# A tanh RNN and an LSTM in one loop: forget gate by tanh, waits of TensorE by place, x1 copied by GpSimd, o's products by k

### What does this kernel compute?

```python
def step(prev_h, xw):                       # layer 0
    next_h = jnp.tanh(prev_h @ Wh + xw)     # xw = x @ Wx + b
x = x + layer0(x)

def step(carry, xz_t):                      # layer 1, c0 = 0
    prev_h, prev_c = carry
    z = xz_t + prev_h @ Wh                  # xz = x @ Wx + b, 1024 wide
    ai, af, ao, ag = jnp.split(z, 4, axis=1)
    i, f, o = sigmoid(ai), sigmoid(af), sigmoid(ao)
    g = jnp.tanh(ag)
    next_c = f * prev_c + i * g
    next_h = o * jnp.tanh(next_c)
x = x + layer1(x)
```

### What does the change do?

The forget gate becomes u = tanh(a/2). VectorE makes (1 + u) c in one operation and the factor of that place in the running sum goes from 1.0 to 0.5, so that the sum holds c itself and tanh(c) loses its scale. The running sum's waits change places: the one on f c is now ahead, and the one on i g is last, on the instruction. TensorE waits for h on a semaphore for each of the four places of a group, counted in fours, so that the loop's own register serves in every wait; the RNN's h is waited for ahead of o's products, and the wait for the next input moves to ScalarE. The copy of x1 for TensorE is made by GpSimd and not by a DMA. o's products go half 0 of h for both blocks, then half 1. tanh(c) of half 1 is put in PSUM, and VectorE makes h of half 1 ahead of the put of o's input sums.

```diff
-        tanh_c = [psum("tanh_c0")[:, 0:BATCH], sbuf("tanh_c1", [128, BATCH])[:]]
+        tanh_c = [psum("tanh_c0")[:, 0:BATCH], gate_acc[:, OUT1, 64:64 + BATCH]]
...
+        def wait_rnn_h(engine, s):
+            if s < LEAD:
+                engine.wait_ge(rnn_h_ready, s + 1)
+            else:
+                engine.wait_ge(rnn_h_next[s % PHASES], (s - LEAD) // PHASES * PHASES + PHASES)
...
-            def load_x1_mm(g):
-                sp.wait_ge(x_acc_ready, g)
-                sp.wait_ge(x1_ready, min((g + 1) * PHASES, T))
-                sp.dma_start(x1_mm[:], x1[:, g % RING]).then_inc(x1_mm_loaded, 16)
...
+            def fill_x1_mm(g):
+                pool.wait_ge(x1_ready, min(g * PHASES + PHASES, T))
+                pool.wait_ge(x_acc_ready, g)
+                nc.gpsimd.tensor_copy(x1_mm[:], x1[:, g % RING]).then_inc(x1_mm_ready, PHASES)
...
+                if s >= LEAD - 1 and p == PHASES - 1:
+                    act.wait_ge(x_mm_loaded, 16 * ((s + 1 - LEAD) // PHASES + 1))
...
-                nc.scalar.activation(forget[:], gate(FORGET), SIGMOID, scale=2 * SUM_SCALE).then_inc(f_ready, 1)
+                nc.scalar.activation(forget[:], gate(FORGET), TANH, scale=SUM_SCALE).then_inc(f_ready, 1)
...
-                nc.scalar.activation(tanh_c[k], new_c[k], TANH, scale=0.5).then_inc(tanh_c_ready[k], 1)
+                nc.scalar.activation(tanh_c[k], new_c[k], TANH).then_inc(tanh_c_ready[k], 1)
...
-            nc.vector.memset(rows[:, :, FACTORS, :, KEEP], 1.0).then_inc(c_zeroed, 1)
+            nc.vector.memset(rows[:, :, FACTORS, :, KEEP], 0.5).then_inc(c_zeroed, 1)
...
             def put_o(t):
-                dve.wait_ge(o_ready, t)
...
-                nc.vector.tensor_tensor(rows[:, :, ADDENDS, :, KEEP], forget[:], sums_c[:, :, :, TERMS - 1], ALU.mult) \
-                    .then_inc(fc_ready, 1)
+                nc.vector.scalar_tensor_tensor(out=rows[:, :, ADDENDS, :, KEEP], in0=forget[:], scalar=1.0,
+                                               in1=sums_c[:, :, :, TERMS - 1],
+                                               op0=ALU.add, op1=ALU.mult).then_inc(fc_ready, 1)
             def make_c(k, t):
-                dve.wait_ge(ig_ready[k], t + 1)
                 if k == 0:
                     dve.wait_ge(fc_ready, t + 1)
+                dve.wait_ge(ig_ready[k], t + 1)
...
                 make_h(0, t)
+                make_h(1, t)
                 if t + 1 < T:
                     put_o(t + 1)
-                make_h(1, t)
                 rnn_turn(t + LEAD)
...
             def lstm_step(n, p):
-                pe.wait_ge(lstm_h_ready[0], n)
+                pe.wait_ge(lstm_h_ready[0][p], n)
...
-                pe.wait_ge(lstm_h_ready[1], n)
+                pe.wait_ge(lstm_h_ready[1][p], n)
...
+                pe.wait_ge(rnn_h_next[p], n)
                 for half in range(HALVES):
                     lstm_product(p, 0, OUT0 + half, 0)
+                for half in range(HALVES):
                     lstm_product(p, 1, OUT0 + half, 0).then_inc(o_sums_ready[half], 1)
-            def group(first):
+            def group(n):
                 for p in range(PHASES):
-                    n = first + p if p > 0 else first
                     lstm_step(n, p)
-                    if p == 0:
-                        pe.wait_ge(x_mm_loaded, n * (16 // PHASES) + (16 - 16 // PHASES))
-                    rnn_step(n + (LEAD - 1), p + LEAD, x_mm[:] if p == 0 else None)
+                    rnn_step(p + LEAD, x_mm[:] if p == 0 else None)
                     if p == 1:
-                        pe.wait_ge(x1_mm_loaded, first * (16 // PHASES) + (16 - 16 // PHASES))
+                        pe.wait_ge(x1_mm_ready, n)
                         lstm_input(x1_mm[:], 0)
```

More of the change, by code:

```diff
@@ L40, in two_layer_program @@
     TANH = mybir.ActivationFunctionType.Tanh
-    SIGMOID = mybir.ActivationFunctionType.Sigmoid
     COPY = mybir.ActivationFunctionType.Copy
@@ L110, in two_layer_program @@
         x_mm_loaded = sem("x_mm_loaded")
-        x1_mm_loaded = sem("x1_mm_loaded")
         slot_free = [sem(f"slot_free{r}") for r in range(RING)]
@@ L127, in two_layer_program @@
         rnn_h_ready = sem("rnn_h_ready")
+        rnn_h_next = [sem(f"rnn_h_next{p}") for p in range(PHASES)]
         x1_ready = sem("x1_ready")
+        x1_mm_ready = sem("x1_mm_ready")
         x_acc_ready = sem("x_acc_ready")
@@ L138, in two_layer_program @@
         o_sums_ready = sems("o_sums_ready")
-        o_ready = sem("o_ready")
         f_ready = sem("f_ready")
@@ L144, in two_layer_program @@
         tanh_c_ready = sems("tanh_c_ready")
-        lstm_h_ready = sems("lstm_h_ready")
+        lstm_h_ready = [[sem(f"lstm_h_ready{k}_{p}") for p in range(PHASES)] for k in range(HALVES)]
         y_ready = sem("y_ready")
@@ L154, in ring, with signal_rnn_h, wait_lstm_h @@
             return s // PHASES % RING
+        def wait_rnn_h(engine, s):
[3 more added lines that the diff above has]
+                engine.wait_ge(rnn_h_next[s % PHASES], (s - LEAD) // PHASES * PHASES + PHASES)
+        def signal_rnn_h(instruction, s):
+            if s < LEAD:
+                instruction.then_inc(rnn_h_ready, 1)
+            else:
+                instruction.then_inc(rnn_h_next[s % PHASES], PHASES)
+        def wait_lstm_h(engine, k, t):
+            engine.wait_ge(lstm_h_ready[k][t % PHASES], t // PHASES * PHASES + PHASES)
         block = ctx.enter_context(nc.Block())
@@ L191, in _ @@
                     store(g - 1)
-                load_x1_mm(g + 1)
                 load_x_mm(g + RING + 1)
@@ L197, in _ @@
                 sp.wait_ge(slot_free[r], 16 + 16 * GROUPS // RING)
-            sp.wait_ge(x1_mm_loaded, 16 * GROUPS)
             sp.wait_ge(x_mm_loaded, 16 * (GROUPS + 1))
@@ L209, in add_x1 @@
                     pool.wait_ge(x_acc_ready, 1)
-                if p == 0 and g > RING:
-                    pool.wait_ge(x1_mm_loaded, 16 * (g - RING))
                 if g >= RING:
                     pool.wait_ge(y_ready, s - RING * PHASES + 1)
-                pool.wait_ge(rnn_h_ready, s + 2)
+                wait_rnn_h(pool, s + 1)
                 nc.gpsimd.tensor_tensor(x1[:, ring(s), :, cols(p)], x_down[:, g, :, cols(p)],
                                         rnn_h[:, (s + 1) % PHASES, :, cols(p + 1)], ALU.add).then_inc(x1_ready, 1)
+            def fill_x1_mm(g):
+                pool.wait_ge(x1_ready, min(g * PHASES + PHASES, T))
+                pool.wait_ge(x_acc_ready, g)
+                nc.gpsimd.tensor_copy(x1_mm[:], x1[:, g % RING]).then_inc(x1_mm_ready, PHASES)
             pool.wait_ge(x_loaded, 16)
@@ L226, in _ @@
                 add_x1(s)
+                if s >= PHASES and s % PHASES == PHASES - 1:
+                    fill_x1_mm(s // PHASES)
+            fill_x1_mm(GROUPS)
         @block.scalar
@@ L235, in _ @@
             act.wait_ge(idle_zeroed, 1)
-            nc.scalar.activation(forget[:, 0], idle[:, 0:BATCH], SIGMOID)
+            nc.scalar.activation(forget[:, 0], idle[:, 0:BATCH], TANH)
             act.wait_ge(cond_loaded, 16)
@@ L248, in rnn_tanh @@
                     act.wait_ge(x1_ready, min(s - PHASES + 1, T))
+                if s >= LEAD - 1 and p == PHASES - 1:
+                    act.wait_ge(x_mm_loaded, 16 * ((s + 1 - LEAD) // PHASES + 1))
                 z = rnn_z.rearrange("q (k c) -> q k c", c=LANES)[:, :, cols(p)]
                 if s >= LEAD:
-                    nc.scalar.activation(rnn_h[:, (s + 1) % PHASES, :, cols(p + 1)], z, TANH).then_inc(rnn_h_ready, 1)
+                    signal_rnn_h(nc.scalar.activation(rnn_h[:, (s + 1) % PHASES, :, cols(p + 1)], z, TANH), s + 1)
                 else:
@@ L255, in rnn_tanh @@
                                                     bias=rnn_b[:, k:k + 1])
-                    last.then_inc(rnn_h_ready, 1)
+                    signal_rnn_h(last, s + 1)
             def gate(bank):
@@ L285, in _ @@
                 c_tanh(0, t)
-                out_tanh(1, t).then_inc(o_ready, 1)
+                out_tanh(1, t)
                 c_tanh(1, t)
@@ L307, in _ @@
                 nc.vector.tensor_scalar(lstm_h[:, 0, k], cond_down[:, k], 2.0, None, ALU.mult) \
-                    .then_inc(lstm_h_ready[k], 1)
+                    .then_inc(lstm_h_ready[k][0], PHASES)
             def rnn_turn(s):
@@ L312, in rnn_turn @@
                 if s > 0:
-                    dve.wait_ge(rnn_h_ready, s + 1)
+                    wait_rnn_h(dve, s)
                 nc.vector.transpose(rnn_z, rnn_acc[:, 0:F]).then_inc(rnn_z_turned, 1)
@@ L374, in make_h @@
                 nc.vector.scalar_tensor_tensor(out=lstm_h[:, (t + 1) % RING, k], in0=tanh_o[:, k], scalar=1.0, in1=tanh_c[k],
-                                               op0=ALU.add, op1=ALU.mult).then_inc(lstm_h_ready[k], 1)
+                                               op0=ALU.add, op1=ALU.mult) \
+                    .then_inc(lstm_h_ready[k][(t + 1) % PHASES], PHASES)
             def make_y(t):
```

(13 more changed lines are left out.)

### Where does the old version spend its time?

How to read it: one execution, slowest core, us unless ns; L and a number is a source line. 1 busy time by engine, 2 the same in 40 slices (tenths; PEclk the granted TensorE clock), 3 DMA queues, 4 the chain that set the end, 5 groups by cost and what they waited for, 6 DMA issues and landing times.

```text
span 509.7 us, 86259 instructions
## 1 busy us (share of the span) xinstructions
PE 479.8 (94%) x39384; PEld 413.9 (81%) x39384; DVE 377.6 (74%) x2670; ACT 344.7 (68%) x2067; POOL 57.8 (11%) x261
## 2 busy tenths in 40 slices
PE   7489999999999999999999999999999999999997
PEld 3378888888888888888888888888888888888886
DVE  4247777777777777777777777777777777777776
ACT  3236777777767777776777777777767776776776
POOL 1001111111111111111111111111111110111110
PEclk9759999999999999999999999999999999999999
DMA  8200000000000000000000000000000000000000
GB/s 290 94 10 11 16 14 12 16 15 11 14 17 10 14 16 16 9 17 16 11 14 17 14 11 17 17 10 15 16 12 13 17 14 11 16 16 9 16 16 11
DMA packets 29322, 11.60 MB, mean 23 GB/s; under 512 B 28368, under 2 KB 28624, under 8 KB 28880
## 3 DMA queue, kind: packets, MB, share of 16 engines
q1 hardware_dynamic: 28824, 11.06, 8.1%
q10 hardware_dynamic: 440, 0.01, 0.1%
HBM read 6.86 MB, written 2.10 MB: 18 GB/s over the span
## 4 chain that ended last, share of the span: by engine, by line
PE 78%; DVE 12%; issue 4%; ACT 3%; DMA 1%; DVEq 0%; ACTq 0%
PE gate_acc L491 52%; PE rnn_acc L452 15%; PE x_acc L452 11%; DVE sums_c L367 5%; DVE rows L360 3%; ACT forget L263 3%; DVE gate_acc L337 2%; DVE lstm_h L374 2%; DMA lstm_b<-lstm_b_dram 1%; DVE rnn_turned L314 1%; ACT rnn_h L254 0%; DVEq L366 0%; ACT rnn_h L251 0%; ACT tanh_c L275 0%; ACTq L232 0%
## 5 line engine op out<-in xcount | busy, mean ns | idle before, releaser
L491 PEld LDWEIGHTS gate_acc<-lstm_h,lstm_wh 128*32 128x32 f32 x32768 | 321.9, 110 | 77.2 <-DVE lstm_h L374 66.0
L491 PE MATMUL gate_acc<-lstm_h,lstm_wh 128*32 128x8 f32 x32768 | 344.5, 179 | 22.6 <-DVE lstm_h L374 14.6
L367 DVE TENSOR_TENSOR_SCAN sums_c<-rows 128x32 f32<-128x32 f32 x512 | 113.2, 221 | 30.6 <-ACT rows L267 3.1
L337 DVE TENSOR_TENSOR gate_acc<-x_sums,lstm_b 128x16 f32<-128x16 f32 (+1 forms) x768 | 133.2, 174 | 2.6 <-ACT tanh_o L271 2.1
L251 ACT ACTIVATE rnn_h<-rnn_turned 128x16 f32<-128x16 f32 x256 | 55.6, 217 | 107.7 <-DVE rnn_turned L314 107.7
L267 ACT ACTIVATE rows<-gate_acc 128x16 f32<-128x16 f32 x512 | 103.1, 201 | 29.1 <-PE gate_acc L491 4.1
L452 PE MATMUL rnn_acc<-rnn_wh,rnn_h 128*8 128x64 f32 (+3 forms) x4224 | 112.8, 224 | 3.3 <-ACT rnn_h L254 3.2
L360 DVE TENSOR_TENSOR rows<-forget,sums_c 128x16 f32<-128x16 f32 x256 | 52.7, 206 | 84.5 <-ACT forget L263 78.2
L217 POOL TENSOR_TENSOR x<-x_down,rnn_h 128x16 f32<-128x16 f32 x256 | 57.3, 224 | 435.0 <-DVE y_down L382 206.4
L275 ACT ACTIVATE tanh_c<-sums_c 128x8 f32<-128x8 f32 x512 | 103.6, 202 | 2.2 <-DVE sums_c L367 1.5
L271 ACT ACTIVATE tanh_o<-gate_acc 128x8 f32<-128x8 f32 x512 | 86.8, 170 | 2.2 <-PE gate_acc L491 2.1
(11 more groups left out here) (33 smaller groups left out, 32.1 us busy)
## 6 DMA issues: line engine op xcount, KB each, us to landing
x_mm<-x_dram SPq DMA_DIRECT2D x65, 32.0 KB, 1.7
x_mm<-x SPq DMA_DIRECT2D x64, 32.0 KB, 1.8
y_dram<-y_down SPq DMA_DIRECT2D x64, 32.0 KB
x_down<-x_dram SPq DMA_DIRECT2D x1, 1888.0 KB, 8.3
lstm_wx<-lstm_wx_dram SPq DMA_DIRECT2D x1, 1024.0 KB, 6.5
lstm_wh<-lstm_wh_dram SPq DMA_DIRECT2D x1, 1024.0 KB, 8.7
rnn_wx<-rnn_wx_dram SPq DMA_DIRECT2D x1, 256.0 KB, 3.1
rnn_wh<-rnn_wh_dram SPq DMA_DIRECT2D x1, 256.0 KB, 3.3
```

The costliest lines, as they stand in the source:

```text
L337: return nc.vector.tensor_tensor(gate_acc[:, banks, 0:blocks * BATCH] .rearrange("q b (n c) -> q b n c", c=BATCH), part[:, :, :, cols(t)], ...
L367: nc.vector.tensor_tensor_scan(sums_c[:, k].rearrange("q c n -> q (c n)"), rows[:, k, ADDENDS].rearrange("q c n -> q (c n)"), rows[:, k, F ...
L491: last = nc.tensor.matmul(gate_acc[LANES * j:LANES * j + LANES, b, BATCH * i:BATCH * i + BATCH], lstm_wh[:, k, j, LANES * n:LANES * n + LA ...
```

### How long did it take before?

| | |
|---|---|
| time, median of 3 (lowest to highest) | 509.83 us (508.48 to 510.65) |
| profiled execution: its own time, its span | 511.5 us, 509.7 us |
| mean granted TensorE clock | 0.98 |
| busy: TensorE products, weight loads | 479.8 us (94%), 413.9 us (81%) |
| busy: VectorE, ScalarE, GpSimd | 377.6 us (74%), 344.7 us (68%), 57.8 us (11%) |
| chain that ended last | PE 78%, DVE 12%, issue 4%, ACT 3%, DMA 1% |

### Did it help?

The edit cost 3.6% of the run time.

The changed kernel takes 528.71 us (median, 528.12 to 529.04) against 510.24 us for the kernel before on the same chip: a ratio of 1.036, 95% interval 1.033 to 1.040. That is 18.5 us more, slower, and above the range of 493 to 516 us.

The account below looks back on a forecast made before the run. The prediction took the round trip of h through one LSTM step as the bound; 0.04 and 0.02 us gained, half lost, left 0.02 to 0.03 us in each of 256 steps, about 6 us: 504 us, range 493 to 516.

Parts of the forecast that it names:

- The loop is bound by the round trip of h: Whole loop: h's path through one LSTM step sets its length; a shorter path shortens it if TensorE can follow.
- Semaphores by place, the copy by GpSimd and f by tanh lie beside the path: nothing: Three parts of the change held to lie off the path from h to h, counted as no gain or loss.
- With the last wait on the instruction itself I take 0.04 us off: Start of the running sum on VectorE: claimed 0.04 us earlier in each step, through the changed order of its waits.
- The put of o's sums behind h of half 1: VectorE, 0.18 us put moved behind h of half 1: h maybe 0.08 us earlier, counted as 0.02 us gained.
- o of half 0 becomes the last input of each step: Strongest slower case: o's order delays tanh(c) and h 0.08 us, less 0.04 saved; 10 us more, 520 us; slower overall 0.29.
- I expect that half of the gain of 0.06 us is lost: Per step: half of 0.06 us lost to o's later tanh or TensorE without slack, leaving 0.02 to 0.03 us.
- A TensorE without slack in steps with input products: TensorE in steps with input products: named as one of two possible causes of losing half the 0.06 us gain.

### Why was the prediction wrong?

The main cause. The change made the signal of each LSTM h add four to a semaphore and not one. In the program as built such an instruction carries no wait; the wait for tanh(c) becomes an instruction of VectorE's own ahead of it. Then h starts 0.10 us after tanh(c) has ended, where it was 0.03 us. This stands on the round trip of h, so the common step goes from 1.85 to 1.92 us. With the counts alone put back to one, the kernel took 506.91 us and not 528.71; with the counts of four alone put into the kernel before, it took 532.88 us and not 510.24. With counts by one and only h's wait put apart by a second, long-met wait, it took 527.79 us: nearly the whole slowdown, with no adding of four at h.

The sum closes in the two traces, which differ by 16.6 us (526.3 against 509.7; the medians of all runs differ by 18.5). Of the 249 steps behind the first six, those under 2 us average 1.917 us against 1.861 us before, which makes 13.9 us; the average gains less than the common step because one step in four took 1.90 us before. Steps of over 2 us, 24 against 9, add 6.3 against 2.4 us above that average, 3.9 us more. That is 17.8 us, less 1.1 us by which the first six steps were shorter: 16.7 us.

What makes the long steps is not settled. They go with the longer list on VectorE: 18 to 25 of them in the kernels with about 4092 instructions there, 7 to 12 in those with 3579, and the instruction queue moved 56 to 57 packets against 52. They stand at fixed places: in the changed kernel, and in it with o's products put back half by half, the same 24 steps are long. No run tried this by itself.

Point by point:

- "The loop is bound by the round trip of h": right. In the kernel before, the changed one and six variants f follows the h of the step before by 0.85 us, and the step changed by what h lost or won.
- "Semaphores by place, the copy by GpSimd and f by tanh lie beside the path: nothing": the first of these three terms is the step that failed. No reason was given for the nothing. Counted in fours the semaphores cost 21.8 us, and on VectorE, which signals them with each h, not on TensorE, which waits on them.
- "With the last wait on the instruction itself I take 0.04 us off" the running sum: half of it came, 0.02 us (medians 0.515 and 0.495 us after the start of f), and the reason was the wrong way round. In the program as built the first wait written is the one carried and the other stands apart: before, i g is carried and f c apart; after, f c is carried and i g apart. In the traces the sum starts 0.10 us after the end of the one whose wait is apart: after f c (0.41 us from the start of f) before, after i g (0.39 us) in the change. The prediction had i g end later than f c, by halving 0.49 us; the first i g takes 0.20 us and ends earlier. No run changed this order alone.
- The put of o's sums behind h of half 1, counted as 0.02 us: nothing. h of half 1 follows h of half 0 by 0.20 us where it was 0.25, but f still follows h of half 0 by 0.85 us.
- "o of half 0 becomes the last input of each step", 520 us: the mechanism is there and was over-priced. o's tanh starts 0.07 us later, but tanh(c) only 0.03. It can begin 0.07 us behind the start of o's tanh, before that has ended; in the kernel before it began 0.13 us behind, so half of the delay had room. Putting the order back gave 6.4 us with the counts by four and 3.7 us with counts by one. It alone makes nothing slower: with o by k and counts by one the kernel is 0.7% faster than before.
- "I expect that half of the gain of 0.06 us is lost": the half was right, the gain was not. With the counts by one and o's old order the rest of the change gives 7.0 us (503.24 against 510.24), 0.03 us in a step and not 0.06, and the sum's 0.02 us is most of it. o's new order takes 3.7 us of that. So without the counts in fours the change gains 3.3 us (506.91), and not the 6 us of the forecast.
- "A TensorE without slack in steps with input products": not seen. From h of half 0 to the next f it is 0.85 to 0.87 us in each of the four places of a group, whatever products a step has. The kernel before does have three steps of 1.85 us and one of 1.90, but in that one it is f c on VectorE that takes 0.25 us and not 0.19, beside an operation of GpSimd. With counts by one and o's products half by half there are three of 1.82 us and one of 1.88: the one in which GpSimd copies x1, where the sum beside the copy takes 0.28 us and not 0.22. So the copy, too, is not quite nothing there.

Rows of the kernel before, then of the one with counts by one and o's products half by half:

```profile
307.89 0.22 POOL L217 TENSOR_TENSOR x<-x_down,rnn_h 128x16 f32<-128x16 f32 x1 [1.72 <-DMA x_mm<-x]
307.90 0.25 DVE L360 TENSOR_TENSOR rows<-forget,sums_c 128x16 f32<-128x16 f32 x1 [0.37 <-ACT forget L263]
```

```profile
307.67 0.24 POOL L232 COPY x_mm<-x 128x64 f32<-128x64 f32 x1
307.70 0.28 DVE L388 TENSOR_TENSOR_SCAN sums_c<-rows 128x32 f32<-128x32 f32 x1
```

Why these operations are longer is not shown: in the changed kernel the copy lies beside the sum as well, which takes 0.22 us there.

The chain of the changed kernel names the RNN's turn and tanh with 18% of the span. That misleads: with the wait of that tanh put apart, the tanh came 0.06 us later after its turn and the step stayed 1.85 us; the kernel took 508.40 us against 506.91. f begins behind that tanh on ScalarE by order alone: when that tanh came later, f followed it by 0.14 us and not by 0.21, and began no later for it.

The Trainium skill's page "Trainium Kernel Development and Optimization", Key Constraints, says that compute semaphores must be incremented by 1; the changed kernel runs with increments of 4, and pays 0.07 us for each h through the wait that this puts apart. Its page "Perfetto Trace Analysis", Identifying Dependency Chains, says that separate semaphore instructions may be put ahead of an instruction that waits on several engines. Here they also stand ahead of instructions with a single wait, because of what they add. The same page, under Per-engine timelines, has an instruction of VectorE sit decoded in a wait queue, while behind a sequencer-only instruction the next one has still to be fetched and decoded. If the wait alone is such an instruction, which the profile's name for it (DVEq) suggests, the 0.10 against 0.03 us agree with that order.

### What carries over to other kernels?

Where a signal stands on the path that bounds a loop, keep its increment at one and its waits at one, and look in the trace for waits that stand alone ahead of it; each costs little, and the loop pays it in every round. If a loop register has to serve in a wait, let the loop count in ones (rounds) rather than the semaphore in fours: the same freedom on the waiting engine, and here 21.8 us less. A semaphore change must be priced on the engine that signals as well as on the one that waits.

### What did the runs show of the hardware?

A wait that stands alone ahead of a VectorE operation delayed it by 0.07 us against the same wait carried by the operation (0.10 against 0.03 us from the end of what it waits for); on ScalarE it was 0.06 us (0.34 against 0.28 us from the start of the turn to the tanh). Adding four itself was not seen to cost anything: 527.79 us with adds of one and the wait apart, 528.71 us with adds of four, which have the RNN's wait apart as well. GpSimd's copy of x1, 0.25 us in each group, left the step at 1.85 us where no wait is apart and o goes by k; with o by half the step with it took 1.88 us against 1.82, the sum beside it 0.28 us against 0.22.
